# Reordering setup statistics and storing the first two batches' residuals per token tile

## The diff under test

VectorE's first statistics of batch 0 (`stats_1(0)`, `mean_1(0)`) move behind the small operations on the weights. The residuals of batches 0 and 1 are stored in eight pieces per batch, one for each token tile, as those of batches 2 and 3 were already. The pieces of batch 1 are issued after the first four row fetches (`load_rows(0)` to `load_rows(3)`) instead of before them. All waits on a store now count eight pieces.

```diff
-        s_outd = sem("s_outd")
-        s_outp = {b: sem(f"s_outp{b}") for b in range(NB, B)}
+        s_outp = {b: sem(f"s_outp{b}") for b in range(B)}
...
         def stored(engine, b):
-            if b < NB:
-                engine.wait_ge(s_outd, (b + 1) * 16)
-            else:
-                engine.wait_ge(s_outp[b], T * 16)
+            engine.wait_ge(s_outp[b], T * 16)
...
-            def store_x1(b):
-
-                sp.wait_ge(s_x1, (b + 1) * T)
-                if b:
-                    sp.wait_ge(s_outd, b * 16)
-                sp.dma_start(tile_tokens(out_rows, b), xb[b % 2][:, :, 0:D]).then_inc(s_outd, 16)
-
             def store_piece(b, i):
 
                 sp.wait_ge(s_x1, b * T + i + 1)
                 sp.dma_start(tile_tokens(out_rows, b)[:, i, :], xb[b % 2][:, i, 0:D]).then_inc(s_outp[b], 16)
...
             load_expert(7)
-            store_x1(0)
+            for i in range(T):
+                store_piece(0, i)
             next_x(0)
-            store_x1(1)
...
             sp.wait_ge(s_lo1, 1)
             for s in range(U):
                 load_rows(s)
+            for i in range(T):
+                store_piece(1, i)
...
             act.wait_ge(s_nmr, 1)
-            act.wait_ge(s_outd, 2 * 16)
+            stored(act, 1)
             for i in range(T // 2):
...
-            stats_1(0, 0, T)
-            mean_1(0)
             dve.wait_ge(s_small, 16 * 10)
             dve.wait_ge(s_u, 1)
...
             v.tensor_copy(b1s[:], b1raw[:]).then_inc(s_b1k, 1)
+            stats_1(0, 0, T)
+            mean_1(0)
             dve.wait_ge(s_wog, 1)
```

More of the change, by code:

```diff
@@ L383, in gated_attention_and_routed_experts @@
         s_pow = sem("s_pow")
-        s_pn = sem("s_pn")
         s_nmr = sem("s_nmr")
@@ L501, in next_piece @@
             def next_piece(b, i):
-                sp.wait_ge(s_outd, (b + 1) * 16)
+                stored(sp, b)
                 sp.wait_ge(s_x16l, (b + 1) * T)
@@ L560, in _ @@
                         store_piece(b, i)
-            sp.wait_ge(s_outd, NB * 16)
-            for b in range(NB, B):
-                sp.wait_ge(s_outp[b], T * 16)
+            for b in range(B):
+                stored(sp, b)
             sp.wait_ge(g_out, S * 16)
```

## The computation

```python
x = x + tanh(g_xattn) * cross_attention(layernorm(x), ctx)   # context: 77 tokens of width 192
h = layernorm(x)
gate = softmax(h @ gate_w + gate_b)                          # 8 experts
val, ix = top_k(gate, 2)
hid = relu(h @ w1[e] + b1[e])                                # 256 -> 1024
y = hid @ w2[e] + b2[e]                                      # 1024 -> 256
x = x + tanh(g_ffn) * sum(val * y[ix])
```

## The kernel as it stood

| | |
|---|---|
| median of 3 runs (lowest to highest) | 609.23 us (607.44 to 609.29) |
| profiled execution: time, span | 609.82 us, 608.1 us |
| granted TensorE clock, mean | 0.918 |
| PE / DVE / ACT / POOL busy | 86% / 68% / 69% / 42% |
| store of a whole batch, issue to landing (median) | 5.7 us |

### Profiler output for the unedited kernel

One profiled execution on the slowest core, in us unless ns is written; L12 is line 12 of the kernel. 1 busy time (PEld: TensorE's weight loads), 2 busy tenths in 40 slices (PEclk: granted clock), 3 DMA queues, 4 the chain that ended last, 5 costly groups with the idle time before them and its releaser, 6 DMA issues.

```text
span 608.1 us, 15492 instructions
## 1 busy us (share of the span) xinstructions
PE 521.4 (86%) x4767; PEld 432.1 (71%) x4767; DVE 410.6 (68%) x1215; ACT 421.8 (69%) x1093; POOL 256.4 (42%) x221
## 2 busy tenths in 40 slices
PE   8958745667979999988899998888999999999991
PEld 4636333435768888766688886777989999999981
DVE  3278878795766668767567787776666666656660
ACT  1659798586546666756566766666778888888880
POOL 3110528604752225677422276663776322332232
PEclk9885655579989999999999999999999999999997
DMA  6999321234424333233322332433332233322221
GB/s 171 369 378 379 127 78 65 82 120 143 110 52 80 72 60 66 46 90 82 72 54 55 63 58 43 100 90 72 73 72 45 48 55 54 55 42 50 38 27 18
DMA packets 47968, 57.06 MB, mean 94 GB/s; under 512 B 7191, under 2 KB 43533, under 8 KB 47759
## 3 DMA queue, kind: packets, MB, share of 16 engines
q1 hardware_dynamic: 32559, 36.60, 20.0%
q0 software_dynamic: 14064, 18.55, 17.3%
q10 hardware_dynamic: 1264, 0.93, 0.5%
HBM read 33.19 MB, written 24.49 MB: 95 GB/s over the span
## 4 chain that ended last, share of the span: by engine, by line
PE 56%; DVE 17%; ACT 11%; issue 9%; another core or an unknown queue 2%; DMA 1%; ACTq 1%; POOL 1%; DVEq 1%; POOLq 0%
PE hid L1864 9%; PE hid L1860 9%; PE bank L1882 6%; PE bank L1884 6%; PE bank L1883 6%; PE hid L1861 4%; PE hid L1863 4%; ACT pool L936 4%; DVE pool L1516 3%; DVE w1l L1031 2%; PE hid L1562 2%; PE bank L1843 2%; PE bank L1706 2%; PE bank L1724 1%
## 5 line engine op out<-in xcount | busy, mean ns | idle before, releaser
L702 POOL DMA_INDIRECT out_dram<-pool,idx x71 | 114.3, 1610 | 230.8 <-DVE pool L1531 118.8
L936 ACT ACTIVATE pool<-hid,b1s 128x128 f32<-128x128 f32 x568 | 166.1, 376 | 36.7 <-remote 15.8
L1860 PE MATMUL hid<-pool,w1h 128*128 128x256 f16 x568 | 156.6, 276 | 13.2 <-DVE pool L1516 6.6
L1882 PE MATMUL bank<-w2h,pool 128*128 x568 | 154.8, 272 | 5.7 <-issue 4.9
L1864 PE MATMUL hid<-pool,w1h 128*128 128x256 f16 x568 | 156.5, 276 | 0.6 <-issue 0.6
L1884 PE MATMUL bank<-w2h,pool 128*128 x568 | 154.8, 273 | 0.8 <-issue 0.8
L1883 PE MATMUL bank<-w2l,pool 128*128 x568 | 154.8, 273 | 0.0
L1516 DVE TENSOR_TENSOR pool<-hid,pool 128x512 f32<-128x512 f32 x142 | 96.6, 689 | 81.9 <-ACT pool L936 81.6
L1863 PE MATMUL hid<-pool,w1l 128*128 128x128 f16 x568 | 125.6, 221 | 0.4 <-issue 0.3
L1861 PE MATMUL hid<-pool,w1l 128*128 128x128 f16 x568 | 125.6, 221 | 0.3 <-issue 0.3
L945 ACT ACTIVATE pool<-pool 128x512 f16<-128x512 f32 x142 | 90.0, 637 | 35.8 <-DVE pool L1516 34.2
(11 more groups left out here) (276 smaller groups left out, 732.4 us busy)
## 6 DMA issues: line engine op xcount, KB each, us to landing
pool<-xs SPq DMA_DIRECT2D x71, 132.5 KB
pool<-in_L_ffn_w_dram SPq DMA_DIRECT2D x8, 1024.0 KB, 9.2
xb<-in_x_dram SPq DMA_DIRECT2D x3, 1024.0 KB
w1h<-in_L_ffn_w_dram SPq DMA_DIRECT2D x2, 1024.0 KB, 11.3
w1l<-in_L_ffn_w_dram SPq DMA_DIRECT2D x2, 1024.0 KB, 12.1
w2h<-in_L_ffn_w_dram SPq DMA_DIRECT2D x2, 1024.0 KB, 14.2
w2l<-in_L_ffn_w_dram SPq DMA_DIRECT2D x2, 1024.0 KB, 12.5
out_dram<-xb SPq DMA_DIRECT2D x2, 1024.0 KB, 5.7
```

Source lines behind the costliest of these rows:

```text
L702: g.indirect_dma_start(out=out_rows, out_offset=bass.IndirectOffsetOnAxis(ap=idx[s % U][:, 0:1], axis=0), in_=y2[s % 3], in_offset=None, c ...
L936: a.activation(hb[:, c * P:(c + 1) * P], bank[c // 2][:, (2 * (c % 2) + 1) * P:2 * (c % 2 + 1) * P], ACT.Identity, bias=b1s[:, ds(e * NH + ...
L1860: t.matmul(o, wh, xhl, start=True, stop=False)
L1882: t.matmul(o, hh[s % 2][:, hs], wh, start=c == 0, stop=False)
```

## Forecast, written ahead of the run

The chain of waits sets the end: batch 1's store landing about 133.0 us holds VectorE 6.3 us longer, about 0.8 of it slack, so 609.2 + 5.5 = 614.7 us, 8 in 10 between 611.0 and 618.5.

## On the chip

Change in run time: +1.1%.

| | before | after |
|---|---|---|
| median of 10 runs | 609.15 us (606.24 to 613.08) | 615.52 us (613.96 to 619.52) |
| profiled execution: time, span | 609.82 us, 608.1 us | 617.96 us, 616.2 us |
| granted TensorE clock, mean | 0.918 | 0.911 |

The ratio after to before is 1.011, 95% interval 1.0082 to 1.0138: 6.4 us slower by the medians.

The account below looks back on a forecast made before the run.

Parts of the forecast that it names:

- mechanism: Batch 1's store, behind four row fetches, lands about 133.0 us; VectorE and ScalarE stop at normalization, VectorE 6.3 us longer.
- slack: About 0.8 us of VectorE's longer stop costs nothing, as VectorE waited that long for ScalarE later on.
- the scatters of batch 0: Before batch 1's row fetches: without a megabyte of stores beside them, they should land near 123 us instead of 126.45.
- the issue of the eight pieces: On SyncE, after the four fetches of batch 1: 2.8 us for eight pieces at 0.35 each.
- Setup and batch 0: VectorE's statistics moved behind setup's small operations, and batch 0's residuals stored in pieces: each worth 0.
- strongest way to no loss: Fetches without their waits issue 0.35 us apart, pieces land by 128, earlier rows pay the rest: 609.5 us; within 0.3%: 0.10.

## Review

### Why the prediction was right, and which term was short

**The main cause.** The change made the kernel 6.4 us slower (615.52 against 609.15 us, ratio 1.011, interval 1.0082 to 1.0138) because the store of batch 1 was put behind four row fetches (the loads of the expert stage's first four slots) in SyncE's program, and the normalization in place of that batch may not start before the store has landed. With the store put back ahead of the fetches, and all else of the change kept, the kernel took 608.65 us, no different from before (interval of the ratio 0.9969 to 1.0021). With nothing but the place of the store changed in the kernel before, still as one transfer, it took 616.0 us. VectorE's wait goes with the number of fetches ahead of the pieces. Those fetches are held until VectorE has made the low half-precision part of expert 6's first weights, called the low part below:

| store of batch 1 | VectorE's wait for it, us | from the start of expert 6's low part to the normalization, us | median, us |
|---|---|---|---|
| one transfer, ahead of the fetches (before) | 0 | 5.74 | 609.51 |
| pieces, ahead of the fetches | 0 | 5.75 | 608.65 |
| pieces, behind one fetch | 3.46 | 9.29 | 613.05 |
| pieces, behind four fetches (after) | 7.34 | 13.17 | 615.52 |
| one transfer, behind four fetches | 6.57 | 12.41 | 616.0 |

The third column is the difference of two starts in one trace, so it leaves out how early or late the run was before. The median of the kernel after was measured in another series than the other four; the kernel before took 609.15 us in that series.

**Why SyncE was late.** The last residual of batch 1 was ready in the kernel after at about 123.2 us (issued at 122.70, 0.49 long), but the first piece was issued at 132.17. SyncE takes its program in order: it waited for the low part of expert 6, which ended at 127.18, needed 1.0 us to its first fetch and 3.94 us for four. The Trainium skill says in "DMA: Bandwidth & Descriptors", section "Anatomy of one DMA — SWDGE (gpsimd) path", that a wait on a semaphore is taken by the issuing sequencer and not by the DMA engines. The trace agrees: SyncE issued no transfer while it waited for the low part, and the data of the store were ready some 9 us before their first piece was issued.

**The terms of the sum.** The prediction was 614.7 us, a loss of 5.5; measured were 6.4. Its mechanism and its slack were right. It had said that the scatters of batch 0 would no longer hold the fetches: they had landed by 126.47 us, before the low part ended. It had the fetches start 1.1 us after their release, and they started 1.0 after; it had 3.91 us for the four, and they took 3.94. The term that was too small was the issue of the eight pieces: 2.8 us, at the 0.35 us that single pieces show elsewhere, where the block took 4.18, or 0.52 each. From the first piece to the landing of the last the prediction had 4.7 us (2.8 and 1.9); the trace has 5.73, which is 3.73 to the start of the last piece and 2.00 from there until it landed. So VectorE waited 7.34 us and not 6.3. From there 0.8 us were to be won back, as VectorE used to wait that long for ScalarE before it made the low half of batch 1's rows (`xext`). These are that line and the first sum of the expert stage, in the kernel before and then in the kernel after, where the wait is gone:

```profile
135.32 2.29 DVE L1313 TENSOR_TENSOR xext<-xb,xext 128x2048 f16<-128x2048 f32 x1 [0.82 <-ACT xext L829]
...
137.53 1.28 DVE L1516 TENSOR_TENSOR pool<-hid,pool 128x512 f32<-128x512 f32 x2
```

```profile
145.68 2.28 DVE L1302 TENSOR_TENSOR xext<-xb,xext 128x2048 f16<-128x2048 f32 x1
...
147.91 0.69 DVE L1505 TENSOR_TENSOR pool<-hid,pool 128x512 f32<-128x512 f32 x1
```

The first sum came 10.38 us later, of which 3.83 were there already at expert 6's low part (124.83 against 121.00). The remaining 6.55 are 0.8 below the wait.

**Setup and batch 0 were worth nothing, as predicted.** VectorE's statistics went into time in which it had waited for TensorE: 2.52 us before its next small copy, of which nothing was left in the profile after. The new order of setup alone took 609.64 us against 609.51 (interval of the ratio 0.9965 to 1.0022). Pieces in batch 0 took away a 0.9 us wait of GpSimd for the store. They are in the kernel that took 608.65 us, whose interval leaves room for some 0.3% at most either way.

**Earlier fetches gained about 0.9 us of the path, too little to show in the time.** As its strongest way to no loss the prediction named fetches 0.35 us apart, pieces that land by 128 us, and rows fetched earlier to pay for the rest. In the kernel after, the fetches came 1.2 us apart though their data were ready, as each has a register read ahead of it, and the last piece landed at 137.9 us. With pieces ahead of the fetches, the fetches began 0.99 us after the low part instead of 4.17, and the low half of batch 1's rows began 13.42 us after the start of that part instead of 14.32. That is 0.9 us of the path. The median was 0.86 us below that of before, which these runs can't tell from nothing. Whatever it is, it comes without putting the store behind the fetches.

**The two profiles differ by more than the change.** Their spans differ by 8.1 us, the medians by 6.4. In the profile after, the first softmax stage of batch 0 began at 46.03 us, 3.9 later than before. TensorE had stood idle for 4.29 us, waiting for ScalarE's squares of expert 1's weights, and then its first eight products with the value weights took 3.78 us instead of 1.98: from 32 to 38 us the granted clock was at the half level, 0.50 to 0.54, where the kernel before had 1.00. Whether the order of setup has a part in it is open. The kernel with that order and the pieces ahead of the fetches kept 1.00 there and began the stage at 41.95, earlier than any, so the order doesn't always bring it. But the other three profiles with that order show products of 3.13 to 3.78 us, and the two with the old order 1.98. Over the runs the order alone showed no cost, as said above. Later the profile after won some back: from one final sum of the expert stage to the next, near 290 us, went 10.65 us before (285.52 to 296.17) and 8.46 after (296.69 to 305.15). In the longer one the clock was 0.50 from 287 to 289 us, against 1.00 all through the shorter, and ScalarE waited 2.90 us, against 0.56, for something that the trace doesn't name.

### What to carry to other kernels

A transfer that gates an engine's next step has to be ordered by when its data are ready and who waits for it, not only by what it collides with: here a store whose data were ready went behind fetches with a later release, and 7.3 us of two engines' time went with it. Before transfers are moved behind others on the same issuing engine, add up that engine's waits and issue times up to the last of them, with the issue time taken from a block of them back to back. If a transfer should leave the path of another, cutting it into pieces that leave early did it here: the kernel with the pieces ahead got the earlier fetches without the wait.

### What was not expected of the hardware

Eight pieces issued back to back cost SyncE 0.52 us each (4.18 us for eight) in the kernel after, and 0.48 in the kernel with one fetch ahead (3.87 us), against a median of 0.35 for one piece.

Scatters beside the megabyte store landed late. Before, the last scatter of batch 0 left GpSimd at 120.93 us (119.97 + 0.96), and GpSimd's wait for it ended at 126.50, 5.6 us later. With the store behind the fetches it left at 124.76, and GpSimd went on at 126.47, so it took 1.7 us at most. In the kernel with the one transfer behind the fetches it took 2.4 us (121.27 to 123.71), and with the pieces ahead of the fetches 1.8 at most (120.67 to 122.47). Beside a megabyte again, in the kernel with only the order of setup changed, it took 3.8 (123.48 to 127.24). With the store behind them the fetches could have used that time, but they were then held by the low part of expert 6.

A store of one megabyte and eight stores of an eighth landed at nearly the same time: from the issue of the first to the start of VectorE's normalization, 5.0 us for the one (128.75 to 133.75) and 5.8 for the eight (132.17 to 138.00). The Trainium skill gives, in the same section as above, a fit of 2.0 us plus the bytes at 436 GB/s for transfers on the GpSimd path; by it an estimate for one piece of 128 KB is 2.3 us and for the megabyte 4.4. The stores here are SyncE's, and the traces show for them medians of 1.9 to 2.1 us for a piece and 4.7 to 6.7 us for a megabyte, the longest beside the scatters; so the fit is somewhat high for the piece and low for the megabyte.
